# Binned edge passes of a graph network: cell sources spread two pieces ahead into two banks, adjacency and its copy two pieces behind

**Trace summary.** One profiled execution on the slowest core, in us unless ns is written; L12 is line 12 of the kernel. 1 busy time (PEld: TensorE's weight loads), 2 busy tenths in 40 slices (PEclk: granted clock), 3 DMA queues, 4 the chain that ended last, 5 costly groups with the idle time before them and its releaser, 6 DMA issues. The chain is left out here.

```text
span 14733.3 us, 291281 instructions
## 1 busy us (share of the span) xinstructions
PE 10876.3 (74%) x76483; PEld 9652.5 (66%) x76484; DVE 8663.2 (59%) x23645; ACT 4472.5 (30%) x9519; POOL 8302.8 (56%) x8516
## 2 busy tenths in 40 slices
PE   5887877787888888878887566666566666666665
PEld 4777777776777777768886455555555555555554
DVE  5656555566555555551114666667666667666666
ACT  2444333333111111110001333333333333333333
POOL 4444444442544354425351777774777774777774
PEclk9777777777888888879997555555555555555555
DMA  3444444442222222227673344332444332343332
GB/s 116 124 121 120 119 120 119 122 123 81 64 58 59 56 62 57 58 65 261 217 254 114 91 95 95 94 95 63 96 94 95 94 94 66 93 95 95 95 95 54
DMA packets 1180710, 1506.14 MB, mean 102 GB/s; under 512 B 379416, under 2 KB 906803, under 8 KB 1179290
## 3 DMA queue, kind: packets, MB, share of 16 engines
q10 hardware_dynamic: 367424, 691.34, 14.6%
q0 software_dynamic: 272384, 301.97, 11.7%
q1 hardware_dynamic: 539610, 498.60, 11.4%
HBM read 1212.18 MB, written 278.84 MB: 101 GB/s over the span
## 5 line engine op out<-in xcount | busy, mean ns | idle before, releaser
L1978 POOL DMA_INDIRECT rows<-gat_table,idx x2457 | 2359.8, 960 | 1309.3 <-issue 747.8
L1978 POOL DMA_INDIRECT Y<-gat_table,idx x2394 | 2308.6, 964 | 729.5 <-issue 729.5
L853 POOL DMA_INDIRECT bins<-scratch,slots x1288 | 1317.5, 1023 | 1714.5 <-DVE slots L1105 940.1
L865 POOL DMA_INDIRECT rows<-node_table,idx x1386 | 1351.8, 975 | 1567.7 <-DVE msg L1055 816.7
L1024 DVE TENSOR_SCALAR work<-scores,part 128x448 f32<-128x448 f32 x1456 | 989.7, 680 | 1678.4 <-PE scores L889 1661.9
L916 PE MATMUL bank<-xT 112*64 112x120 f32 (+1 forms) x11648 | 1677.2, 316 | 1.7 <-issue 1.7
L1192 ACT ACTIVATE xT<-xT 112x256 f32<-112x256 f32 x1456 | 605.4, 416 | 3368.6 <-DVE xT L1033 3052.9
L916 PEld LDWEIGHTS bank<-xT 112*64 112x64 f32 (+1 forms) x11648 | 1597.7, 171 | 26.8 <-issue 2.2
L1992 PE MATMUL scores<-ident,rep 128*128 128x128 f32 x2436 | 601.0, 424 | 1167.2 <-ACT rep L2083 964.9
L1992 PE MATMUL scores<-ident,scratch 128*128 128x128 f32 x2415 | 595.8, 424 | 1031.2 <-ACT scratch L2083 813.7
L2037 PE MATMUL bank<-sel,msg 128*72 128x32 f32 x9702 | 1308.6, 309 | 0.0
(11 more groups left out here) (249 smaller groups left out, 21483.1 us busy)
## 6 DMA issues: line engine op xcount, KB each, us to landing
work<-in_dst_rows SPq DMA_DIRECT2D x693, 448.0 KB
xT<-bins ACTq DMA_DIRECT2D x1456, 119.0 KB
adj<-work ACTq DMA_DIRECT2D x598, 240.0 KB
work<-adj ACTq DMA_DIRECT2D x184, 780.0 KB
xT<-adj ACTq DMA_DIRECT2D x184, 780.0 KB
bins<-zeros ACTq DMA_DIRECT2D x46, 1547.0 KB, 8.2
work<-in_attr SPq DMA_DIRECT2D x231, 224.0 KB
work<-in_dst_rows SPq DMA_DIRECT2D x693, 64.0 KB
```

Of the source, the lines that this page charges most:

```text
L853: nc.gpsimd.indirect_dma_start(bins, bass.IndirectOffsetOnAxis(slots[u % 2][:, r * G + j:r * G + j + 1], 0), binf[r][:, j, :], None).then_ ...
L865: nc.gpsimd.indirect_dma_start(rows[s][:, k, 0:D], None, table, bass.IndirectOffsetOnAxis(idx[s][:, k:k + 1], 0)).then_inc(s_rows[s].handl ...
L1978: nc.gpsimd.indirect_dma_start(rows[s][:, j, :], None, gat_table, bass.IndirectOffsetOnAxis(idx[s % RR][:, j:j + 1], 0)).then_inc(s_rows[s ...
```

**Timings so far.**

| | us |
|---|---|
| median of 3 runs | 14729.03 |
| lowest, highest | 14726.67, 14738.22 |
| the profiled execution, its own time | 14735.18 |
| its span in the profile | 14733.3 |
| 1000 to 2000 us (first pass): PE, DVE, ACT, POOL busy | 802.30, 595.57, 396.63, 477.17 |
| 4200 to 4800 us (a later pass): PE, DVE, ACT, POOL busy | 523.03, 340.04, 99.68, 285.95 |
| granted TensorE clock in these two stretches | 0.77, 0.84 |
| reductions L1095 (one a block) from 1000 to 2000 us | 13 |

**Reference program.**

```python
def _sage_conv(x, src, dst, ea, Wl, bl, Wr):
    msg = jax.nn.relu(x[src] + ea)              # ea = edge_attr @ emb_ea, the same in all three
    s = jax.ops.segment_sum(msg, dst, num_segments=N)
    cnt = jax.ops.segment_sum(jnp.ones((msg.shape[0],), msg.dtype), dst, num_segments=N)
    agg = s / jnp.maximum(cnt, 1.0)[:, None]
    return agg @ Wl + bl + x @ Wr
```

**Patch.** Cell sources are spread two pieces ahead, into two banks in turn (one of them held the rank counts and, in the later passes, a second edge product). The rank counts take the free end of the bank of the edge products and are made ahead of the block's first edge product; `place` also waits until that product is packed. Adjacency and its copy come two pieces behind instead of one. In the first pass the plain group's rows are added at piece 5 and summed at piece 8, all in the same block; before, they were added at piece 1 and summed in the next block. In the later passes the additions after piece 0 join those after piece 3, and the block's sum is added at piece 4 instead of 2.

```diff
@@ -750,9 +750,11 @@
             width = D + 1 if first_pass else D
             attr_ring = attr_first if first_pass else attr_later
             AR = len(attr_ring)
-            ea_banks = [bank[0]] if first_pass else [bank[0], bank[1]]
-            at_plain = [1] if per == 1 else [1, 5, 9]
-            flush = [0, 3, 7, 12]
+            ea_banks = [bank[0]]
+            at_plain = [5] if first_pass else [1, 5, 9]
+            at_sums = 8
+            flush = [0, 3, 7, 12] if first_pass else [3, 7, 12]
+            add_at = 2 if first_pass else 4
             at_bin = [1, 4, 7, 10]
             at_aux = [2, 4, 6, 9, 11]
             assert len(at_plain) == per and n1 - per * B in (0, 1)
@@ -762,13 +764,13 @@
             payf = [c.rearrange("p (k w) -> p k w", w=PW) for c in pays]
             lo16 = [c.bitcast(B16).rearrange("p (k w) -> p k w", w=2 * PW)[0:SL, :, 2 * D + 1:2 * D + 2] for c in pays]
             binf = [c.rearrange("p (j w) -> p j w", w=PW) for c in pay]
-            spread, adj_sum = bank[2], bank[4]
+            spread, adj_sum = [bank[2], bank[1]], bank[4]
             joint = [bank[3]] if first_pass else [bank[3], bank[4]]
             sums = [bank[5]] if first_pass else [bank[5], bank[7]]
             JR, SR = len(joint), len(sums)
             plain_sum = bank[6][0:width, 0:WIN]
             aux_sum = bank[7][D:P, 0:WIN]
-            rank_sum = bank[1][:, 0:TS]
+            rank_sum = bank[0][:, G * D:G * D + TS]
             stored = bins[0:NBK * SL * TS, :].rearrange("(b p t) w -> b p (t w)", p=SL, t=TS)
 
             def acc_of(b, j):
@@ -884,9 +886,9 @@
                     def spread_cells(qn, b, u, it, i):
 
                         s, lap = laps(NPC, u, it, i, RR)
-                        wait(pe, (s_pays[s], 16 * lap + 16), (q["near_ready"], qn))
+                        wait(pe, (s_pays[s], 16 * lap + 16), (q["near_ready"], qn - 1))
                         for c in range(PC):
-                            last = nc.tensor.matmul(spread[:, c * SL:(c + 1) * SL], lo16[s][:, c, :].broadcast_to([SL, P]),
+                            last = nc.tensor.matmul(spread[(NPC * u + i) % 2][:, c * SL:(c + 1) * SL], lo16[s][:, c, :].broadcast_to([SL, P]),
                                                     ident16[0:SL, 0:SL], start=True, stop=True)
                         last.then_inc(q["spread"].handle, 1)
 
@@ -926,7 +928,7 @@
                         n = per * b + j
                         a, lap = laps(per, u, it, j, AR)
                         wait(pe, (s_attr[a], 16 * lap + 16), (q["rows_free"], n - len(ea_banks) + 1),
-                             *([(q["pay_ready"], GB * (b + LEAD) + 1 if binned_ahead(b) else GB * B)] if first_pass else []))
+                             *([(q["pay_ready"], GB * (b + LEAD) + 2 if binned_ahead(b) else GB * B)] if first_pass else []))
                         nc.tensor.matmul(ea_banks[n_of(u, j) % len(ea_banks)][:, 0:G * D], attr_ring[a][0:G * EA, :], emb[:], start=True, stop=True
                                          ).then_inc(q["ea_ready"].handle, 1)
 
@@ -947,20 +949,24 @@
 
                         return (b, u, it, j - 1) if j else (*after(b, u, it, -1), per - 1)
 
+                    def two_before(b, u, it, i):
+
+                        return (b, u, i - 2) if i > 1 else (*after(b, u, it, -1)[:2], NPC + i - 2)
+
                     def plain_event(b, u, it, j):
                         plain_ea(b, u, it, j)
-                        if not (isinstance(b, int) and b == 0 and j == 0):
+                        if not (first_pass or isinstance(b, int) and b == 0 and j == 0):
                             plain_sums(*plain_before(b, u, it, j))
 
                     def bin_event(b, u, r):
                         m = GB * b + r
+                        if r == 0:
+                            wait(pe, (q["pay_ready"], m), (q["bins_counted"], b + 1))
+                            nc.tensor.matmul(rank_sum, earlier16[:], in_bins[:], start=True, stop=True).then_inc(q["ranked"].handle, 1)
                         wait(pe, (s_attr_bin[r], 16 * (b + 1)), (q["pay_ready"], m),
-                             *([(q["rows_free"], b - LEAD + 1)] if r == 1 else []))
+                             *([(q["slot_ready"], b + 1)] if r == 1 else []), *([(q["rows_free"], b - LEAD + 1)] if r == 2 else []))
                         nc.tensor.matmul(bank[0][:, 0:G * D], attr_bin[r][0:G * EA, :], emb[:], start=True, stop=True
                                          ).then_inc(q["bin_ea_ready"].handle, 1)
-                        if r == 0:
-                            wait(pe, (q["bins_counted"], b + 1), (q["slot_ready"], b))
-                            nc.tensor.matmul(rank_sum, earlier16[:], in_bins[:], start=True, stop=True).then_inc(q["ranked"].handle, 1)
 
                     def aux_event(b, u, it, j):
                         g = (GB + per) * b + j
@@ -976,8 +982,8 @@
                         ahead = after(b, u, it, LEAD)
                         for i in range(NPC):
                             qn, k = NPC * b + i, NPC * u + i
-                            if not (isinstance(b, int) and qn == pieces - 1):
-                                spread_cells(qn + 1, *spot(b, u, it, i, 1))
+                            if not (isinstance(b, int) and qn + 2 >= pieces):
+                                spread_cells(qn + 2, *spot(b, u, it, i, 2))
                             fetch(qn, k, i)
                             if first_pass:
                                 if i in at_bin and binned_ahead(b):
@@ -986,9 +992,11 @@
                                     aux_event(b, u, it, at_aux.index(i))
                             if i in at_plain:
                                 plain_event(b, u, it, at_plain.index(i))
+                            if first_pass and i == at_sums:
+                                plain_sums(b, u, it, 0)
                             begun = isinstance(b, int) and b == 0
-                            if first_pass and not (begun and i == 0):
-                                adjacency(*spot_before(b, u, it, i))
+                            if first_pass and not (begun and i < 2):
+                                adjacency(*two_before(b, u, it, i))
                             if i in flush:
                                 n = flush.index(i)
                                 for k in range(flush[n - 1] if n else 0, i + 1):
@@ -1003,8 +1011,10 @@
                             for r in range(GB):
                                 bin_event(b, b, r)
                     spread_cells(0, 0, 0, 0, 0)
+                    spread_cells(1, 0, 0, 0, 1)
                     over_blocks(body, B)(pe.Fori)
                     if first_pass:
+                        adjacency(B - 1, (B - 1) % UB, NPC - 2)
                         adjacency(B - 1, (B - 1) % UB, NPC - 1)
                     add_cells(B - 1, (B - 1) % UB, NPC - 1)
                     end = after(B - 1, (B - 1) % UB, (B - 1) // UB, 1)
@@ -1021,7 +1031,7 @@
 
                     def near_cells(qn, k):
                         wait(ve, (q["spread"], qn + 1), (q["fetched"], qn - R + 1))
-                        nc.vector.tensor_scalar(near[k % R], spread[:, 0:PC * SL], part1[:], None, ALU.is_equal).then_inc(q["near_ready"].handle, 1)
+                        nc.vector.tensor_scalar(near[k % R], spread[k % 2][:, 0:PC * SL], part1[:], None, ALU.is_equal).then_inc(q["near_ready"].handle, 1)
 
                     def far_cells(qn, s, lap):
                         wait(ve, (s_pays[s], 16 * lap + 16), (q["cells_summed"], qn - RR + 1), *([(q["adj_ready"], qn - RR + 1)] if first_pass else []))
@@ -1068,7 +1078,7 @@
                         plain_add(b, u, it, j)
                         if j:
                             plain_accumulate(b, u, it, j - 1)
-                        elif not (isinstance(b, int) and b == 0):
+                        elif not (first_pass or isinstance(b, int) and b == 0):
                             plain_accumulate(*after(b, u, it, -1), per - 1)
 
                     LINKS = 6 + 3 + 3
@@ -1099,7 +1109,7 @@
 
                     def place(b, u):
                         link.offset = LINKS * b
-                        wait(ve, (q["ranked"], b + 1), *[(s_binned[r], 16 * G * (b - 1)) for r in range(GB)])
+                        wait(ve, (q["ranked"], b + 1), (q["pay_ready"], GB * b + 1), *[(s_binned[r], 16 * G * (b - 1)) for r in range(GB)])
                         link(nc.vector.tensor_tensor(both[:, :, 0:TS], bc(rank_sum, [P, GT, TS], 1), hot[:], ALU.mult))
                         link(nc.vector.tensor_reduce(ranks[:, :], both, AX, ALU.add))
                         nc.vector.scalar_tensor_tensor(slots[u % 2][:], ranks[:, :], float(TS), remb[:, :], ALU.mult, ALU.add
@@ -1124,7 +1134,7 @@
                         for i in range(NPC):
                             qn, k = NPC * b + i, NPC * u + i
                             s, lap = laps(NPC, u, it, i, RR)
```

(11 more changed lines are left out.)

**Forecast.** TensorE was taken to set the pace, with holes made by other engines; 6.4 us times 44 first-pass blocks (280 us) plus 100 us in later passes gave 14729 - 380 = 14350 us, range 14130 to 14610.

**Outcome.** Faster: a run takes 4.7% less time than it did.

The changed kernel takes 14042.74 us (median of 4, 14029.25 to 14053.8) against 14727.85 us before, a ratio of 0.9533 (95% interval 0.9516 to 0.9549): 685 us faster, where 380 us were forecast, and below the range, whose lower end was 14130 us.

What follows compares the result with a forecast made beforehand.

Steps and rivals of the forecast that it cites:

- the clock's term: First pass: about 1 us a block saved because fewer matmuls run at the half clock that follows the long hole.
- The early comparison: First pass, piece 1: DVE compares while TensorE still adds cells, so the splitting of sources starts about 2.9 us sooner.
- Moving the plain group to piece 5: First pass: removes the 4.39 us for which DVE holds back piece 1's join; counted as 3.5 us a block.
- Placing would wait 1 us more: First pass: DVE's placing now also waits for the first packing, costing 1 us a block.
- The adjacency's lag: First pass: brings nothing, since its 0.88 us wait is for ScalarE's copy, which keeps its place.
- Later passes: 1.5 us of pauses a block: Over 66 blocks, shorter pauses after bursts and part of the 1.76 us hole gone save 1.5 us each, 100 us.
- 0.3 us three times a block from the early spreading: Later passes: the step after each long burst of additions no longer waits for a fresh comparison, some 0.3 us each.
- The moved additions: Later passes: no single addition at piece 0 and the block's add at piece 4 remove about 0.6 us a block.
- The forecast's way to the other side: First-pass blocks wait 7 us more, later blocks get a 1 us hole, ending near 14800 us; chance of slower 0.07.

**Why the prediction was wrong.**

The main cause of the gain is TensorE's own work at its higher clock. In the three passes the change saved 694 us, 402 us as shorter busy time for nearly the same matmuls and 292 us as fewer and shorter pauses; counted from the clock records, some 370 of the 402 us are the clock. The forecast had the direction, and it had the pauses (338 us in its sum, 5.4 us for each of 44 blocks and 100 us for the later passes; 292 measured), but the whole sum was 380 us.

The step that failed is the clock's term: "about 1 us more because fewer matmuls run at the half clock that follows the long hole" for 44 blocks of the first pass, and nothing at all for the later passes. That is 44 us against the 402 measured (242 in the first pass, 160 in the other two). In the first pass the half clock behind the long hole of each block lasted 23.6 us in the median before and 6.0 us after. That pauses in the later passes carry such a price was shown by filling them: the kernel before, given one useless product of about 0.9 us in each of three pauses a block of the later passes, and six in the hole of each block of the first pass, became 341 us faster. All but some 7 of these came in the later passes, where the granted clock rose from 0.85 to 0.97. The changed kernel had the same thing left to gain: filled in the later passes alone, it took 232 us less, at 0.99. For the first pass, whose share is the larger, no filling reached up to the hole's end; there the clock's part is counted from the trace and from the kernel with the plain group put back.

The other terms, one by one:

- The early comparison (DVE compares a piece's sources one piece sooner) lets the splitting of sources start 2.9 us sooner. Right: the hole shrank from 7.97 to 4.80 us, and with the early spreading alone the idle time of the first pass fell by 130 us, 2.9 us a block. It took 81 us of busy time with it, which the forecast had not.
- Moving the plain group to piece 5 was put at 3.5 us of waiting a block. Right in kind, but twice too large as a pause and too small in all: putting it back alone cost 256 us in the first pass, 5.8 us a block, of which 77 us, 1.7 us a block, were pauses and 180 us were TensorE's busy time at the lower clock. With the group at piece 1 the matmuls still ran at half clock 21 us behind the hole (23.9 us in the median of the blocks).
- Placing would wait 1 us more for the first packing. Not seen: DVE waited at most 1.5 us in all ahead of placing in 15 blocks.
- The adjacency's lag brings nothing. Right: the wait for ScalarE's copy came to 3.8 us a block, 4.0 before, and of two kernels that differ in this pass by the lag alone the one with it took 3366.7 us for the pass and the other 3350.1; both had the plain group at piece 1.
- Later passes: 1.5 us of pauses a block. Right as a total: 1.4 and 1.2 us. But of its parts, 0.3 us three times a block from the early spreading is too much (alone it saved 0.6 us of pauses a block), and it was a loss on balance: the clock fell from 0.85 to 0.78 and the pass took 1402 instead of 1354 us. The moved additions, put at 0.6 us a block, were worth 5.5 us in the first of the later passes on top of it, 177 us, of which 151 us were busy time and 26 us, 0.8 us a block, pauses.

The forecast's way to the other side (ranks, packing and placing in one chain, and a hole from the lost addition at piece 0) did not come about: from 1000 to 2000 us TensorE waited neither ahead of the rank counts nor ahead of an edge product, and in the first of the later passes its longest wait became 1.8 us instead of 2.4.

The Trainium skill says in "TensorE: Matmul & The Clock Gate", section "A second HAM failure mode: psum-queue depth-cycling", of one measured kernel that the engine idled briefly between groups of matmuls, often enough for its clock to go back and forth between the half and the full level, and that the price was paid in throughput between bursts. This case's traces agree: in the later passes of the kernel before TensorE waited 384 times ahead of a spread, 0.9 us in the mean; the clock stood at 0.85 and came to 0.97 once three of the pauses of each block were filled. By that section a clock term was due for the later passes too, whose granted clock before the change was 0.84 from 4200 to 4800 us.

What stays open is why the clock is 0.78 with the early spreading alone and 0.85 before it, although the idle time is smaller (149.6 against 168.4 us in a stretch) and the pauses of over 1 us are as many (99). The moved additions took away the pauses of over 2 us (25 in that stretch, none in the changed kernel), and the clock rose to 0.89; but the kernel before had 27 of them at 0.85, so their number alone does not settle it. Open too is why the half clock behind the first pass's hole lasts so much longer with the plain group at piece 1. The runs show that it is so, and that filled pauses remove most of the first difference; the rule by which the chip decides was not tried, nor was a filling that covers the long hole up to its end. Nor were the parts of each step taken apart: with the early spreading the later passes also lose their second bank of edge products, and with the moved additions the addition of the block's sum moves too.

**What to carry to other kernels.**

Where the granted clock of a stretch lies below 1, price a change in two sums: the pauses that it removes, and the busy time that the same matmuls would be spared at full clock; here the second was the larger, 402 against 292 us. Compare busy time at an equal count of instructions, and check with the granted clock how much of a fall is clock: here some 370 of 402 us. A cheap probe of what the clock is worth is to fill the pauses with products nobody reads; and fewer pauses do not ensure a higher clock, so the clock of each part of a change has to be measured.

**What was not expected of the hardware.**

- Added work made the kernel faster: 96 useless products of 128x448 in each later pass took the kernel before from 14727.33 to 14386.22 us, and the granted clock of these passes from 0.85 to 0.97, though the pauses that they filled were of 1.0 to 2.5 us, two thirds of them under 1.3. (The 264 such products in the first pass brought 7 us.)
- A pause of 3.48 us left behind 4.74 us of filling gave the same slow fetch (1.73 us) as a pause of 7.97 us with no filling, and the first pass kept its length: 3553.6 against 3560.5 us.
- Removing pauses lowered the clock once: with the spreading ahead alone the later pass idled 19 us less and its clock fell from 0.85 to 0.78. All pauses that went were under 1 us.
- TensorE can work long at the lower level without a pause: behind the hole of the kernel before it was busy from 1420.4 to 1431.3 us without a break, at a granted clock of 0.50, and in the changed kernel from 1508.4 to 1519 us.
